# Cross-attention and a 16-expert feed-forward on 8 cores: four-row reciprocals, K weight in four column pieces, V bias moved behind the attention product, and a new order of the steps

## The chip, the cores and the metric

The kernel runs on all 8 cores of one Trainium2 chip. Each core takes one batch element: 1024 tokens of 512 features, and its context of the same shape. The metric is device time in microseconds (us) of the slowest core. Cores 0 to 3 sit on one die, cores 4 to 7 on the other. The cores do not talk to each other. Engines are named as in the profile: PE is TensorE (its weight loads are PEld), DVE is VectorE, ACT is ScalarE, POOL is GpSimd, SP is SyncE, which here only issues DMAs.

## The reference

```python
def _L0_xattn_ref(Q, K, V, Wq, bq, Wk, bk, Wv, bv, Wo, bo):   # Q: x normalised, K = V: context
    q = Q @ Wq + bq
    k = K @ Wk + bk
    v = V @ Wv + bv
    ...                                                       # 16 heads of 32
    scores = jnp.einsum('bhqd,bhkd->bhqk', q, k) / jnp.sqrt(jnp.float32(D_K))
    win = (rel >= -WINDOW) & (rel <= WINDOW)                  # WINDOW = 128
    scores = jnp.where(win[None, None], scores, NEG)
    probs = jax.nn.softmax(scores, axis=-1)
    out = jnp.einsum('bhqk,bhkd->bhqd', probs, v)
    ...
    return out @ Wo + bo

def _L0_ffn_ref(x, expert_sel, keys, values, route_scale):
    ...                                                       # sigmoid router, best 4 of 16, normed
    scores_all = jax.nn.relu(jnp.einsum('btd,edh->bteh', x, keys))
    values_all = jnp.einsum('bteh,ehv->btev', scores_all, values)
    ...
    out = (selected * sel_val[..., None]).sum(axis=2)

x = x + _L0_xattn_ref(_layernorm(x, axis=-1), ctx_1024, ctx_1024, ...)
x = x + _L0_ffn_ref(_layernorm(x, axis=-1), expert_sel, keys, values, route_scale)
```

A row of `probs` sums to one, so a bias on V adds the same vector to every row of `out`. That is why it can be added to V or to `out`.

## The kernel before

Every product of full precision is made of three PE passes over split numbers: an operand is rounded to a high part (ACT, names in `_hi`) and the rest is a low part (DVE or POOL, names in `_lo`). The passes are hi by hi, lo by hi and hi by lo (`PRODUCTS`).

The work of a core is a list of small steps. Each kind of step has a row of numbers in `TIMES`, its planned begins. All steps of all kinds are sorted by these numbers, and each engine runs its own steps in that order. So the table sets the order on every engine and nothing else. Semaphores make each step wait for its inputs and for its buffers. No engine passes over a waiting step.

The steps that matter here:

- `job`: one PSUM bank of the projections. `tc` and `tx` transpose a 128-token tile of the context and of the normalised x (8 of each, 4 PE transposes a tile). `k` and `q` project 128 of the 512 features (group g) of 512 tokens (half): 12 matmuls of 512 columns. `v` projects one 128-token tile to 512 features. A `k`, `q` or `v` job is cut into three `begin` parts of 4 matmuls, and other steps may stand between them. After a job, `round` on ACT makes its high part and `evac` on DVE its low part and frees the bank. Jobs after the first 24 all use bank 0, so each waits for the `evac` of the one before it.
- `weight`, `weight_lo`: the split of a half of a weight (1024 columns) by ACT, and then by DVE or POOL (`SPLIT_BY_DVE`). The K weight comes in two column halves.
- `ln_stats`, `ln_rstd`, `ln_apply`: the first layer norm, on DVE, POOL and DVE.
- The attention runs over 128 units (`u`): a group of 4 heads, a tile of 128 queries, a head. A unit's 128 queries see at most 384 keys (256 for the first and last tile). `score` (PE), `mask` (DVE, also the row's maximum), `exp` (ACT, also the row's sum), `invert` (DVE, the reciprocal of the sums of two units), `norm` (POOL, multiplies the row by its reciprocal), `turn` (PE, transposes the 128x128 blocks), `move` (ACT or DVE, copies them out of PSUM), `pv` (PE, probabilities by V). Ten units can be between `exp` and `turn` (`RING`). Scores of the first 64 units come in rows of four units (`score_rows`), the later ones read q and k from stacks that went through DRAM (`store`, `load_stack`).
- `o_hi`, `o_lo`: the split of the attention output of a group. `out`: the output projection. `res_bias` on POOL adds the output bias to x, which is loaded again for this (`load_res`). `out_evac` on DVE adds it to the product and frees the bank for the next `out`.
- `turn2`, `logits` and the router, then 32 runs over the experts (16 for each 512 tokens): `raw` (load), `split`, `split_lo`, `hidden` (12 matmuls), `act_hi`, `act_lo`, `value` (12 matmuls), `add` (DVE, weighs by the gate and adds to x). The first runs lie between the last attention steps. `final` stores a tile.

In the first microseconds SP issues, in this order: context tiles 0 and 1, K half 0, context tiles 2 and 3, K half 1, x (two loads), the K and Q biases, the rest of the context, and small tables. PE starts with `tc` 0 to 3 and then `k` jobs of groups 0 and 1. The `k` jobs of half 0 wait for the low part of `tc` 3, since each reads all four tiles.

Of the kernel before, what the change touches and what calls it, by code (L numbers as in the profile page):

```python
# [53 lines left out]
JOBS = STARTUP_JOBS + FILL_JOBS  # L54
JOBS_ON_TWO = 6
# [4 lines left out]
MOVED_BY_ACT = tuple(c == "1" for c in "11100101111110111111110110101001111011010101110101101111100101100111011101100111111111111111010101111011110101111100111111011111")  # L60

TIMES = {
        "job": (409, 455, 933, 983, 1232, 1325, 1416, 1507, 1597, 1688, 1779, 1894, 1940, 2033, 2124, 2286, 2471,
# [5 lines left out]
        "round": (487, 554, 1015, 1072, 1642, 1811, 1875, 1972, 2247, 2371, 2549, 2822, 2886, 3046, 3264, 3330, 3387,  # L69
        3629, 3904, 4278, 4712, 5351, 8441, 9076, 9392, 9714, 9973, 10239, 10817, 11504, 14242, 14942),  # L70
        "evac": (564, 633, 1082, 1151, 1755, 2009, 2083, 2152, 2332, 2459, 2616, 2946, 3019, 3113, 3340, 3414, 3483,
        3703, 4007, 4352, 4788, 5455, 5917, 6609, 6943, 7395, 7916, 8515, 9170, 9487, 9807, 10064, 10306, 10924,
        11586, 12196, 12848, 13668, 14339, 15035),
        "store": (1841, 2095, 2418, 3031, 4092, 4438, 4873, 5541, 11009, 11672, 14424, 15120),
# [133 lines left out]
        "logits": (17906, 26923),  # L208
        "logits_evac": (18213, 27229),
        "logits_turn": (18321, 27338),  # L210
        "router_exp": (18401, 27491),
        "route": (18437, 18978, 19349, 27747, 28251, 28934),
}

# [968 lines left out]
```

## Time and profile before

| | us |
|---|---|
| median of 3 runs | 410.35 |
| lowest and highest of them | 410.01 and 410.44 |
| profiled execution, its own time | 411.4 |
| span of its slowest core (core 4) | 409.3 |
| spans of the other cores | 404.6 to 407.2 |
| PE busy on core 4 | 385.1 (94% of the span) |
| DVE, ACT, POOL busy | 274.0, 205.7, 181.9 |

The span runs from the first to the last instruction of a core. The profiled execution's own time is 2.1 us longer than its longest span. The profile is of core 4. The busy time of PE says how long some matmul was in the array, and matmuls overlap, so two busy stretches can hold different amounts of work. What PE does is better read from the starts of its instructions.

### The profile page before, as it was taken

The page shows a single profiled execution, that of the slowest core. Times are in us where ns is not written, and L with a number is a line of the kernel's source. Part 1 is how long each engine was busy: PE and PEld are TensorE (multiplying, and loading weights), DVE is VectorE, ACT ScalarE, POOL GpSimd, SP SyncE. Part 2 cuts the span into 40 slices and gives each one's busy share as a digit, 9 for nine tenths or more (in the row PEclk, how much of TensorE's full clock was granted, in tenths as well). Part 3 has the DMA queues.
Part 4 walks back from the last instruction along what each step waited for, and adds up shares of the span by engine and source line. Part 5 has one row for each costly group of instructions (what it writes and reads, how often), then busy time and mean ns, then how long its engine had stood idle before and what let it go on. Part 6 is the DMA issues. An engine that isn't in the chain of part 4 may idle for free.

```text
span 409.3 us, 6998 instructions; the slowest of 8 cores (404.6 to 409.3 us)
## 1 busy us (share of the span) xinstructions
PE 385.1 (94%) x2212; PEld 297.4 (73%) x2212; DVE 274.0 (67%) x705; ACT 205.7 (50%) x505; POOL 181.9 (44%) x229
## 2 busy tenths in 40 slices
PE   2889979998999997999999999999999999999996
PEld 2678757665657765777777777887888888888884
DVE  3664767676757774777886845595986655556665
ACT  3254775567777786686776743123233333332220
POOL 1302274333343457834456586132654445445530
PEclk9999989999899998999999999999999999999999
DMA  7944442000357675734103061111333533332302
GB/s 195 261 149 117 158 117 87 2 2 2 96 136 183 141 203 143 215 83 94 51 28 103 7 201 53 51 51 54 103 104 93 192 101 103 103 103 81 100 0 103
DMA packets 38451, 42.69 MB, mean 104 GB/s; under 512 B 3328, under 2 KB 23808, under 8 KB 38416
## 3 DMA queue, kind: packets, MB, share of 16 engines
q1 hardware_dynamic: 37552, 40.68, 35.3%
q10 hardware_dynamic: 864, 1.57, 1.0%
q8 instruction: 18, 0.29, 0.3%
q14 instruction: 17, 0.14, 0.1%
HBM read 34.90 MB, written 6.82 MB: 102 GB/s over the span
## 4 chain that ended last, share of the span: by engine, by line
PE 87%; DMA 4%; DVE 3%; ACT 2%; issue 2%; POOL 1%; DVEq 0%; SPq 0%; ACTq 0%
PE bank L1132 21%; PE bank L1157 20%; PE bank L998 10%; PE bank L1055 9%; PE bank L1007 6%; PE bank L1094 6%; PE bank L1075 5%; PE bank L1039 3%; PE bank L1020 2%; DMA c_in<-ctx_dram 2%; DMA q_scratch<-q_stage 2%; PE bank L989 2%; PE bank L1112 1%; POOL wv_lo L650 1%; PE bank L1104 1%
## 5 line engine op out<-in xcount | busy, mean ns | idle before, releaser
L940 DVE SCALAR_TENSOR_TENSOR x<-bank,gates,x 128x512 f32<-128x512 f32 x128 | 90.8, 746 | 51.7 <-PE bank L1157 51.5
L664 POOL TENSOR_SCALAR probs<-probs,row_inv 128x384 f32<-128x384 f32 (+1 forms) x128 | 71.7, 574 | 83.5 <-DVE row_inv L858 83.2
L727 ACT ACTIVATE probs<-neg_scores,neg_max 128x384 f32<-128x384 f32 (+1 forms) x128 | 74.9, 589 | 10.3 <-DVE neg_max L849 10.1
L849 DVE CUSTOM_DVE_ANT_0 neg_scores<-bank,window 128x384 f32<-128x384 f32 (+1 forms) x128 | 63.7, 516 | 12.8 <-PE bank L1039 7.3
L682 POOL TENSOR_TENSOR values_lo<-raw_expert,values_hi 128x512 fp32r<-128x512 f32 x32 | 41.3, 1290 | 46.0 <-ACT values_hi L766 46.0
L1055 PE MATMUL bank<-ident,probs 128*128 128x128 f32 x352 | 55.8, 282 | 3.8 <-POOL probs L664 2.9
L509 ACT COPY probs_t<-bank 128x384 f32<-128x384 f32 (+1 forms) x94 | 40.3, 454 | 38.0 <-PE bank L1055 35.8
L682 POOL TENSOR_TENSOR keys_lo<-raw_expert,keys_hi 128x512 fp32r<-128x512 f32 x32 | 41.4, 1294 | 38.7 <-ACT keys_hi L766 38.7
L1055 PEld LDWEIGHTS bank<-ident,probs 128*128 128x128 f32 x352 | 41.9, 143 | 18.7 <-issue 11.0
L774 ACT ACTIVATE active_hi<-bank 128x512 fp32r<-128x512 f32 x32 | 19.1, 597 | 64.3 <-PE bank L1132 43.6
L1157 PE MATMUL bank<-values_hi,active_hi 128*128 128x512 f32 x128 | 51.1, 399 | 0.1
L1132 PE MATMUL bank<-x_t_hi,keys_hi 128*128 128x512 f32 x128 | 50.7, 396 | 0.0
L1157 PE MATMUL bank<-values_lo,active_hi 128*128 128x512 f32 x128 | 49.9, 390 | 0.0
L1132 PE MATMUL bank<-x_t_hi,keys_lo 128*128 128x512 f32 x128 | 49.9, 390 | 0.0
L1157 PE MATMUL bank<-values_hi,active_lo 128*128 128x512 f32 x128 | 49.9, 390 | 0.0
L1132 PE MATMUL bank<-x_t_lo,keys_hi 128*128 128x512 f32 x128 | 49.9, 390 | 0.0
L766 ACT CAST values_hi<-raw_expert 128x512 fp32r<-128x512 f32 x32 | 19.9, 622 | 33.3 <-PE bank L1157 33.3
L1157 PEld LDWEIGHTS bank<-values_hi,active_hi 128*128 128x128 f32 x128 | 24.0, 188 | 6.2 <-issue 0.9
L1132 PEld LDWEIGHTS bank<-x_t_hi,keys_hi 128*128 128x128 f32 x128 | 24.0, 188 | 5.3 <-issue 0.4
L1132 PEld LDWEIGHTS bank<-x_t_hi,keys_lo 128*128 128x128 f32 x128 | 24.0, 188 | 5.1
L1157 PEld LDWEIGHTS bank<-values_hi,active_lo 128*128 128x128 f32 x128 | 24.0, 188 | 5.1
L1132 PEld LDWEIGHTS bank<-x_t_lo,keys_hi 128*128 128x128 f32 x128 | 24.1, 188 | 4.4
(122 smaller groups left out, 651.5 us busy)
## 6 DMA issues: line engine op xcount, KB each, us to landing
raw_expert<-L_ffn_keys_dram SPq DMA_DIRECT2D x32, 256.0 KB, 2.8
raw_expert<-L_ffn_values_dram SPq DMA_DIRECT2D x32, 256.0 KB, 2.6
stack_k<-k_scratch SPq DMA_DIRECT2D x12, 320.0 KB, 8.1
stack_q<-q_scratch SPq DMA_DIRECT2D x12, 256.0 KB, 4.4
c_in<-ctx_dram SPq DMA_DIRECT2D x4, 512.0 KB, 9.5
x_in<-x_dram SPq DMA_DIRECT2D x4, 512.0 KB, 9.0
k_scratch<-k_stage SPq DMA_DIRECT2D x4, 512.0 KB, 3.6
q_scratch<-q_stage SPq DMA_DIRECT2D x4, 512.0 KB, 8.1
```

What stands on the lines that cost most here:

```text
L509: eng.copy(dst, src).then_inc(pt_by_act, 1)
L664: pool.tensor_scalar(p, p, row_inv[:, u % RING:u % RING + 1], 1.0, ALU.mult, ALU.mult).then_inc(normed, 1)
L682: pool.tensor_tensor(split_w[what][1][:, n % 2, :], raw_expert[number % NRAW][:], split_w[what][0][:, n % 2, :].bitcast(F32), ALU.subtract ...
L727: act.activation(probs[:, u % RING, lo:hi], neg_scores[:, u % NSM, lo:hi], ACT.Exp, bias=neg_max[:, u % RING:u % RING + 1], scale=-1.0, ac ...
L849: dve.tensor_tensor_reduce(out=neg_scores[:, u % NSM, lo:hi], in0=bank[score_ring(u)][:, lo:hi], in1=window[:, lo:hi], scale=-SCALE, scala ...
L940: dve.scalar_tensor_tensor(out=x2[blk][:, t, :], in0=bank[value_ring(n * TB + t)][:], scalar=gates[:, blk, t, e:e + 1], in1=x2[blk][:, t, ...
L998: last = pe.matmul(dst[:], w[q][a][:, c, g * P:g * P + P], x_t[s][:, c] if q == "q" else c_t[s][:, half * TB:half * TB + TB, c], start=(m ...
L1007: last = pe.matmul(dst[:], c_t[s][:, t, c], w["v"][a][:, c, :], start=(m == 0), stop=(m == 3 * C - 1))
L1055: last = pe.transpose(bank[turn_ring(u)][:, col:col + P], probs[:, u % RING, col:col + P], ident[:])
L1094: last = pe.matmul(out_bank[blk][:], o_t[a][c][:, t * P:t * P + P], w["o"][v][:, c, :], start=(m == 0), stop=(m == 3 * C - 1))
L1132: last = pe.matmul(hidden_bank[:], split_w["keys"][a][:, n % 2, c * P:c * P + P], x2_t[blk][s][:, c, :], start=(c == 0 and m == 0), stop=( ...
L1157: last = pe.matmul(bank[value_ring(number)][:], active[a][:, n % 2, t * P:t * P + P], split_w["values"][v][:, n % 2, :], start=(m == 0), s ...
```

## The change

1. `invert` makes the reciprocals of four units at once in place of two: 32 instructions for 64. The sums, maxima and reciprocals get 12 columns in place of 10. `norm` of the first unit of a four now waits for `exp` of the fourth.
2. The K weight is loaded and split in four pieces of 128 columns. Pieces 0 and 1 are loaded before context tiles 2 and 3, pieces 2 and 3 behind them. The K bias is loaded before x. The first two `k` jobs (groups 0 and 1 of half 0) are cut by token columns in place of by products: 12 matmuls of 256 columns over tiles 0 and 1, which can run before `tc` 2 and 3, and 12 of 256 columns over tiles 2 and 3. Of the K pieces, DVE makes the low part of 0, 1 and 3 and POOL that of 2.
3. V is copied out of PSUM without its bias (`v_copy`), two of the eight tiles by ACT. The bias is added in `o_hi` and `o_lo`, as a scalar of each partition. The 256 KB broadcast of the V bias is gone, and a 2 KB load stands in its place.
4. The low part of both O weight halves is made by POOL. Before, DVE made both.
5. The very last `value`, `add` and store are cut in two halves of 256 columns.
6. All of `TIMES`, and which engine does each `move`, is new.

```diff
-HALVES = (("k", 0), ("k", 1), ("q", 0), ("q", 1), ("v", 0), ("v", 1), ("o", 0), ("o", 1))
+PIECES = (("k", 0), ("k", 1), ("k", 2), ("k", 3), ("q", 0), ("q", 1), ("v", 0), ("v", 1), ("o", 0), ("o", 1))
-SPLIT_BY_DVE = (0, 2, 4, 6, 7)
+SPLIT_BY_DVE = (0, 1, 3, 4, 6)
+SUMS = 12
+INVERTED = 4
+EARLY_JOBS = JOBS[:6]
+EARLY = [("job", "tc", 0), ("job", "tc", 1), ("begin", "k", 0, 0, 0), ("begin", "k", 1, 0, 0), ("job", "tc", 2),
+         ("job", "tc", 3), ("job", "k", 0, 0), ("job", "k", 1, 0)]
+V_BY_ACT = tuple(c == "1" for c in "01100000")
 TIMES = {
-        "job": (409, 455, 933, 983, 1232, 1325, 1416, 1507, 1597, 1688, 1779, 1894, 1940, 2033, 2124, 2286, 2471,
...
-                        act.copy(o_t[0][st % GROUPS][:], o_bank[:]).then_inc(o_hi, 1)
+                        act.activation(o_t[0][st % GROUPS][:], o_bank[:], ACT.Identity,
+                                       bias=bias["v"][:, st % GROUPS:st % GROUPS + 1]).then_inc(o_hi, 1)
...
-                        dve.tensor_tensor(v_all[:, t, :], job_bank(args)[:], bias_v[:], ALU.add).then_inc(job_free, 1)
+                        dve.tensor_copy(v_all[:, t, :], job_bank(("v", t))[:]).then_inc(v_by_dve, 1)
...
-                        u = 2 * args[0]
-                        if u >= RING:
-                            dve.wait_ge(normed, u + 2 - RING)
-                        dve.wait_ge(exped, u + 2)
+                        u = INVERTED * args[0]
+                        if u >= SUMS:
+                            dve.wait_ge(normed, u + INVERTED - SUMS)
+                        dve.wait_ge(exped, u + INVERTED)
...
+                            if job in EARLY_JOBS:
+                                pe.wait_ge(job_free, nth("evac", turn, 2 * part + 1))
...
+                                cols, first, count = slice(part * 2 * P, part * 2 * P + 2 * P), 2 * part, 2
+                                mine = list(enumerate(terms))
```

Three places show what the new table does. The first is DVE at the start. Its first rows before, where `c_t` is the transposed context and `wk_lo` the low part of the K weight:

```order
3 L838 TENSOR_TENSOR c_t_lo<-bank,c_t_hi 128x512 [waits job_hi] x2
4 L794 TENSOR_TENSOR wk_lo<-raw_weight,wk_hi 128x4x256 [waits weight_hi]
5 L838 TENSOR_TENSOR c_t_lo<-bank,c_t_hi 128x512 [waits job_hi] x2
6 L810 BN_STATS ln_st<-x_in_52 128x6 [waits got_x0]
7 L811 BN_AGGR ln_mv<-ln_st 128x2 [waits ln_linked]
```

And now:

```order
3 L871 TENSOR_TENSOR c_t_lo<-bank,c_t_hi 128x512 [waits job_hi] x2
4 L829 TENSOR_TENSOR wk_lo<-raw_weight,wk_hi 128x4x128 [waits weight_hi] x2
5 L871 TENSOR_TENSOR c_t_lo<-bank,c_t_hi 128x512 [waits job_hi]
6 L829 TENSOR_TENSOR wk_lo<-raw_weight,wk_hi 128x4x128 [waits weight_hi]
7 L871 TENSOR_TENSOR c_t_lo<-bank,c_t_hi 128x512 [waits job_hi]
8 L845 BN_STATS ln_st<-x_in_52 128x6 [waits got_x0]
9 L846 BN_AGGR ln_mv<-ln_st 128x2 [waits ln_linked]
```

The layer norm of x still stands behind the low part of `tc` 3, and `tc` 3 itself now stands behind 24 matmuls on PE, where it stood before them. On DVE the two low parts of K (`kq`) now stand ahead of the first `ln_apply`.

The second place is PE at the four later x tiles, `tx` 4 to 7 (`x_in`). L989 and L1025 are the transposes of a `tx` job, L1039 and L1083 are `score_rows`, L1055 and L1099 are `turn`. Before:

```order
345 L1055 MATMUL bank<-ident,probs 128x128 [waits normed,pt_by_act]
346 L1055 MATMUL bank<-ident,probs 128x128
347 L989 MATMUL bank<-ident,x_in_67 128x128 [waits xn_ready,job_free]
348 L989 MATMUL bank<-ident,x_in_67 128x128 x3
349 L989 MATMUL bank<-ident,x_in_67 128x128 [waits xn_ready,job_free]
350 L989 MATMUL bank<-ident,x_in_67 128x128 x3
351 L1039 MATMUL bank<-kq 128x384 [waits masked] x4
352 L1039 MATMUL bank<-kq 128x384 x8
```

And now:

```order
362 L1042 MATMUL bank<-x_t_hi,wq_lo 128x512
363 L1083 MATMUL bank<-kq 128x384 [waits masked] x4
364 L1083 MATMUL bank<-kq 128x384 x8
365 L1025 MATMUL bank<-ident,x_in_66 128x128 [waits xn_ready,job_free]
366 L1025 MATMUL bank<-ident,x_in_66 128x128 x3
367 L1099 MATMUL bank<-ident,probs 128x128 [waits normed,pt_by_act]
368 L1099 MATMUL bank<-ident,probs 128x128
369 L1099 MATMUL bank<-ident,probs 128x128 [waits normed,pt_by_dve]
370 L1099 MATMUL bank<-ident,probs 128x128
```

Two more `turn` steps follow, then the next `tx`. So four `turn` steps now stand between the first two `tx` jobs, which stood back to back. The last `q` job of the first half (row 362) now ends one `score_rows` before the first of them. On DVE, the `invert` of those four units stands behind the low part of that `q` job.

The third place is POOL around the O weight and the reload of x (`x_0` is x with the output bias, L671 and L699). Before, DVE split the O weight and POOL had:

```order
29 L664 TENSOR_SCALAR probs<-probs,row_inv 128x384 [waits inverted] x24
30 L671 TENSOR_TENSOR x_0_106<-x_0_106,bias_o 128x512 [waits got_res0,got_const]
31 L671 TENSOR_TENSOR x_0_106<-x_0_106,bias_o 128x512 [waits got_res0]
32 L664 TENSOR_SCALAR probs<-probs,row_inv 128x256 [waits inverted]
33 L671 TENSOR_TENSOR x_0_106<-x_0_106,bias_o 128x512 [waits got_res0]
34 L682 TENSOR_TENSOR keys_lo<-raw_expert_94,keys_hi 128x512 [waits split_hi]
```

And now:

```order
29 L678 TENSOR_TENSOR wo_lo<-raw_weight,wo_hi 128x1024 [waits weight_hi]
30 L692 TENSOR_SCALAR probs<-probs,row_inv 128x384 [waits inverted] x4
31 L678 TENSOR_TENSOR wo_lo<-raw_weight,wo_hi 128x1024 [waits weight_hi]
32 L692 TENSOR_SCALAR probs<-probs,row_inv 128x384 [waits inverted] x8
33 L710 TENSOR_TENSOR keys_lo<-raw_expert_93,keys_hi 128x512 [waits split_hi]
34 L710 TENSOR_TENSOR keys_lo<-raw_expert_94,keys_hi 128x512 [waits split_hi]
35 L692 TENSOR_SCALAR probs<-probs,row_inv 128x256 [waits inverted] x4
36 L710 TENSOR_TENSOR values_lo<-raw_expert_95,values_hi 128x512 [waits split_hi]
37 L699 TENSOR_TENSOR x_0_105<-x_0_105,bias_o 128x512 [waits got_res0,got_const]
```

The four norms of tile 7 no longer stand behind the reloaded x. On SP, the reload is now issued behind the store of `q` group 2 to DRAM, where it was issued ahead of it.

## Rows read from the trace of the kernel before

**Rows 1.** Page: busy us, share of the span and instructions of each engine
```profile
PE 385.1 (94%) x2212; PEld 297.4 (73%) x2212; DVE 274.0 (67%) x705; ACT 205.7 (50%) x505; POOL 181.9 (44%) x229
```
**Rows 2.** Cores view: span of a core and its mean granted TensorE clock
```profile
core 4: 409.3 us, clock 0.987
```
**Rows 3.** PE in order of time: start us, us, engine, line, tiles, idle before
```profile
12.91 0.79 PE L998 MATMUL bank<-c_t_hi,wk_hi 128*128 128x512 f32 x1 [1.40 <-DVE c_t_lo L838]
13.50 0.63 PE L998 MATMUL bank<-c_t_lo,wk_hi 128*128 128x512 f32 x1
13.93 0.63 PE L998 MATMUL bank<-c_t_hi,wk_lo 128*128 128x512 f32 x1
...
16.48 0.40 PE L998 MATMUL bank<-c_t_hi,wk_lo 128*128 128x512 f32 x1
...
17.18 0.40 PE L998 MATMUL bank<-c_t_hi,wk_lo 128*128 128x512 f32 x1
17.41 0.39 PE L998 MATMUL bank<-c_t_hi,wk_hi 128*128 128x512 f32 x1
...
20.14 1.03 PE L989 MATMUL bank<-ident,x_in 128*128 128x128 f32 x8
...
29.37 1.04 PE L989 MATMUL bank<-ident,c_in 128*128 128x128 f32 x8
```
**Rows 4.** ACT in order of time, the start
```profile
8.21 1.04 ACT L698 CAST wk_hi<-raw_weight 128x1024 fp32r<-128x1024 f32 x1
10.69 0.58 ACT L717 CAST c_t_hi<-bank 128x512 fp32r<-128x512 f32 x1 [1.44 <-PE bank L989]
```
**Rows 5.** DVE in order of time, the start
```profile
8.29 0.69 DVE L838 TENSOR_TENSOR c_t_lo<-bank,c_t_hi 128x512 fp32r<-128x512 f32 x1 [0.16 <-ACT c_t_hi L717]
9.29 1.22 DVE L794 TENSOR_TENSOR wk_lo<-raw_weight,wk_hi 128x1024 fp32r<-128x1024 f32 x1 [0.30 <-ACT wk_hi L698]
...
13.10 0.70 DVE L810 BATCH_NORM_STATS2 ln_st<-x_in 128x6 f32<-128x512 f32 x1 [0.25 <-DMA x_in<-x_dram]
...
16.14 0.54 DVE L818 TENSOR_SCALAR x_in<-x_in,ln_mv,ln_rs 128x512 f32<-128x512 f32 x1
```
**Rows 6.** Windows of core 4: busy us of each engine, then clock, DMA share, GB/s
```profile
101.82:105.10 3.28, 3.28 (x15) 2.84 (x16) 2.58 (x8) 1.81 (x6) 1.44 (x3) 0.50 0.02 5
...
159.84:163.20 3.36, 3.36 (x9) 2.65 (x8) 1.13 (x4) 2.73 (x9) 3.36 (x5) 0.50 0.78 178
```
**Rows 7.** PE in order of time: pauses at the V weight, at V, at Q
```profile
57.12 0.50 PE L1007 MATMUL bank<-wv_hi,c_t_hi 128*128 128x512 f32 x1 [1.58 <-POOL wv_lo L650]
...
73.53 0.85 PE L1075 MATMUL bank<-probs_t,v_all 128*32 128x384 f32 x8 [0.44 <-DVE v_all L832]
...
115.20 0.50 PE L998 MATMUL bank<-x_t_hi,wq_hi 128*128 128x512 f32 x1 [0.48 <-DVE q_stage L823]
```
**Rows 8.** PE in order of time: pauses at the later x tiles
```profile
100.41 0.66 PE L989 MATMUL bank<-ident,x_in 128*128 128x128 f32 x4 [1.82 <-DVE x_t_lo L838]
...
106.38 0.66 PE L989 MATMUL bank<-ident,x_in 128*128 128x128 f32 x4 [0.90 <-DVE x_t_lo L838]
```
**Rows 9.** PE in order of time: pauses ahead of the output projection
```profile
147.36 0.52 PE L1055 MATMUL bank<-ident,probs 128*128 128x128 f32 x3 [0.84 <-POOL probs L664]
158.70 0.41 PE L1055 MATMUL bank<-ident,probs 128*128 128x128 f32 x2 [1.81 <-POOL probs L664]
```
**Rows 10.** POOL in order of time: low part of the V weight, norms, reloaded x
```profile
54.07 2.90 POOL L650 TENSOR_TENSOR wv_lo<-raw_weight,wv_hi 128x1024 fp32r<-128x1024 f32 x1 [0.39 <-ACT wv_hi L698]
...
145.11 2.11 POOL L664 TENSOR_SCALAR probs<-probs,row_inv 128x384 f32<-128x384 f32 x2 [5.07 <-DVE row_inv L858]
147.40 1.15 POOL L664 TENSOR_SCALAR probs<-probs,row_inv 128x384 f32<-128x384 f32 x2 [0.18 <-DVE row_inv L858]
...
155.59 2.50 POOL L671 TENSOR_TENSOR x<-x,bias_o 128x512 f32<-128x512 f32 x2 [2.50 <-DMA x<-x_dram]
```
**Rows 11.** DVE in order of time, the last three adds
```profile
404.50 2.06 DVE L940 SCALAR_TENSOR_TENSOR x<-bank,gates,x 128x512 f32<-128x512 f32 x3
```

More of the change, by code:

```diff
@@ L213 @@
+        "final": (31179, 31255, 31331, 31688, 39726, 39802, 39878, 39974),
+        "res_bias": (15643, 15774, 16426, 16845, 22885, 23015, 23144, 23533),
+        "out_evac": (15794, 16202, 16644, 17064, 23669, 24078, 24479, 24959),
[6 rows of a table added]
+        "logits": (18108, 25685),
+        "logits_evac": (18443, 25992),
+        "logits_turn": (18691, 26098),
+        "router_exp": (18759, 26154),
+        "route": (18858, 19402, 19951, 26182, 26746, 27426),
 }
@@ L416, in build_kernel, with wait_v @@
         jobs = [it[1:] for it in items if it[0] == "job"]
+        def wait_v(eng, t):
+            mine = V_BY_ACT[t]
+            eng.wait_ge(v_by_act if mine else v_by_dve, sum(by_act == mine for by_act in V_BY_ACT[:t + 1]))
         def wait_left(eng, number):
-            eng.wait_ge(job_free, nth("evac", *jobs[number]))
+            if jobs[number][0] == "v":
+                wait_v(eng, jobs[number][1])
+            else:
+                eng.wait_ge(job_free, nth("evac", *jobs[number]))
         def wait_last_job(eng, which):
@@ L511, in move_turned, with columns @@
                 eng.tensor_copy(dst, src).then_inc(pt_by_dve, 1)
+        def columns(n, t):
+            step = D // 2 if (n, t) == (RUNS - 1, TB - 1) else D
+            return [(part, slice(part * step, (part + 1) * step)) for part in range(D // step)]
         def stored_by_act(blk, t):
@@ L516, in store_out @@
         def store_out(eng, blk, t):
-            eng.wait_ge(added, nth("add", blk * NE + NE - 1, t))
-            eng.dma_start(out[0, (blk * TB + t) * P:(blk * TB + t + 1) * P, :], x2[blk][:, t, :]
-                          ).then_inc(out_stored, 16)
+            for part, cols in columns(blk * NE + NE - 1, t):
+                eng.wait_ge(added, nth("add", blk * NE + NE - 1, t) + part)
+                eng.dma_start(out[0, (blk * TB + t) * P:(blk * TB + t + 1) * P, cols], x2[blk][:, t, cols]
+                              ).then_inc(out_stored, 16)
         def raw_number(what, n):
@@ L571, in _ @@
                     elif kind == "load_weight":
-                        wait_weight_lo(sp, weight_number(*args) - 2)
+                        name, half = args
+                        earlier = (("k", 2 * half), ("k", 2 * half + 1)) if name == "q" else ((("q" if name == "v" else "v"), half),)
+                        for piece in earlier:
+                            wait_weight_lo(sp, weight_number(*piece))
                         if args[0] == "o":
@@ L1155, in _ @@
                                 wait_moved(pe, last_moved(UNITS - 1, by_act))
-                        for m, (a, v) in enumerate(PRODUCTS):
-                            last = pe.matmul(bank[value_ring(number)][:], active[a][:, n % 2, t * P:t * P + P],
-                                             split_w["values"][v][:, n % 2, :], start=(m == 0), stop=(m == 2))
-                        last.then_inc(value_done, 1)
+                        for part, cols in columns(n, t):
+                            if part:
+                                pe.wait_ge(added, earlier + part + 1)
+                            dst = bank[value_ring(number + part)][:, cols]
+                            for m, (a, v) in enumerate(PRODUCTS):
+                                last = pe.matmul(dst, active[a][:, n % 2, t * P:t * P + P], split_w["values"][v][:, n % 2, cols],
+                                                 start=(m == 0), stop=(m == 2))
+                            last.then_inc(value_done, 1)
 INPUTS = ["x", "ctx_1024", "L0_xattn_Wq", "L0_xattn_bq", "L0_xattn_Wk", "L0_xattn_bk", "L0_xattn_Wv", "L0_xattn_bv",
```

205 lines of the change are left out of this document (109 added, 96 removed), and 194 rows, old and new, of the table TIMES.

## The prediction

> **What bounds the kernel now.** I read the page first. PE is busy for 94% of the span and no other engine for more than 67% [rows 1]. So the time is the work of PE plus what PE loses, and the change leaves the work of PE nearly as it is: the same products, with 48 matmuls of 256 columns in place of 24 of 512 at the start, and three matmuls cut in two at the end. DVE, ACT and POOL matter only where PE stands still for them, and so does every edit of this change. I then read PE in order of time and looked for its pauses and for the matmuls that are paced at half clock.
>
> The pauses of core 4, the slowest [rows 2], are few. At the start PE waits for the low part of context tile 3, and its K matmuls begin at 12.91. They follow each other at 0.43 us until 16.48 and at 0.23 us from 17.18 on, which are the paces of 1.2 and 2.4 GHz [rows 3]. Later it pauses for the V weight (1.58), for V (0.44), for Q (0.48) [rows 7], for x tiles (1.82 and 0.90) [rows 8] and for normed rows (0.84 and 1.81) [rows 9]. The windows show the granted clock at half for about 3.4 us after some of these [rows 6]: such a fall costs up to 1.7 us of PE work.
>
> **The start (item 2 of the change).** Before, the x tiles follow the K matmuls at 20.14 and the fifth context tile comes at 29.37 [rows 3]. Now I chain it. ACT took up K half 0 at 8.21 with no pause [rows 4], and a piece of a quarter needs fewer bytes to land, so it is there. A cast of 512 columns takes 0.58 [rows 4]: 8.8. DVE is free of the second low part at 8.98 [rows 5] and a piece takes about half of 1.22 [rows 5]: the first K piece is ready at 9.6, and K starts at 9.7, 3.2 us earlier than at 12.91. This is the gain that the edit is worth at most.
>
> What gives it back: 256 columns take half of 0.43 at half clock and about 0.12 at full clock, half of 0.23. The clock came 3.55 us after K began [rows 3], so here at 13.25. Until then 17 of the 24 matmuls run, the other 7 take 0.8: 14.1. Only now do context tiles 2 and 3 follow, eight transposes in about 0.9: 15.0. Their two high parts have a K piece between them on ACT and their low parts one on DVE; after the first high part (15.3) come 0.58, 0.58 and then 0.69 on DVE, with the K piece hidden beside them: about 17.3, allowing for hand-overs and for DVE's own K piece. PE stands from 15.0 to 17.3. The second halves take 24 x 0.12 = 2.9: 20.2. Meanwhile DVE begins the layer norm at 17.3, not at 13.10. Three tiles of statistics took 16.14 - 13.10 = 3.04 [rows 5]: 20.35. Then stand the low parts of two K jobs at about 0.7 each and the first `ln_apply` at 0.54 [rows 5]: 22.3. PE stands from 20.2 to 22.3 and x tile 0 begins 2.2 us later than at 20.14. From there to the fifth context tile PE has 16 transposes, 24 matmuls of 0.23 and the small router transposes, 7.5 us in all, and the pause for x tile 3 that it had before is covered: 29.9 against 29.37. **Start: +0.5 us**, between -1.0 (if the clock rises at once and ACT and DVE keep up) and +1.5 (if all 24 matmuls are slow).
>
> **The clock in the start.** The two new pauses are 2.3 and 2.1 us. After the pause of 1.82 us at the x tiles [rows 8] the clock was at half from 101.82 on [rows 6]. If it falls at 17.3 the second halves take up to 1.5 us longer and the K low parts, which stand ahead of `ln_apply` on DVE, with them. Between 0 and +1.7; the nearest row is a shorter pause with a fall, so I take **+1.4**.
>
> **The V weight.** The chain is the same, two casts on ACT and then POOL, and PE fills it with five turns and a row of scores where it had four and a row: **0**.
>
> **V and Q (items 3 and 6).** The product that waited for V (0.44) now stands behind the next twelve matmuls, and Q's next job (0.48) behind a row of scores and two turns [rows 7]: **-0.9**, between -0.9 and 0. The bias itself costs nothing on PE: it rides in the two passes over the attention output.
>
> **The x tiles (place two).** Before, PE lost 1.82 + 0.90 = 2.7 here [rows 8]. Four turns, 0.9 us, now fill the first wait. But the first x tile now stands 0.8 us (a row of scores) behind the `q` job whose bank it needs, and the two passes that free it take 1.5: a pause of 0.7. The four turns need normed rows, whose reciprocal waits on DVE behind that same low part, so they come at POOL's pace of 0.5 us a unit, not at PE's 0.22: 0.8. Second x tile: 0.6. Third: a row of scores and two turns (1.4) against 1.8: 0.4. Fourth: two turns (0.65) against 1.8: 1.2. In all 3.7, **+1.0**, between -1.7 (the four turns fill and nothing new waits) and +2.3.
>
> **Before the output projection (place three).** At 155.59 POOL had stood 2.50 us for the reloaded x, then added two tiles, and only then normed the row that PE waited 1.81 us for [rows 9, 10]. Now four norms stand ahead of that add, and this pause goes. Behind it is the first `out_evac`, which needs the reloaded x and POOL's add: the reload is issued later, and I count 0.7 for it. The O weight costs POOL two passes, about 2.9 each like its pass over the V weight [rows 10], ahead of units 64 and 68; the second delays its turn by about 0.9. The 0.84 at 147.36 goes: that norm and the next took 2.11 us for two where two take 1.15 [rows 10], while DVE made the second O low part. So -2.65 + 1.6 = **-1.0**, between -2.65 and +1.0.
>
> The Trainium skill, SBUF — State Buffer, "SBUF: two separate sides", says that VectorE with two SBUF inputs and GpSimd take turns at one port pair, and the loser waits for the whole instruction. The long norm [rows 10] agrees. By that rule the 0.84 us goes with the move to POOL; if the norm was long for another reason it stays, and the sum is 0.8 higher.
>
> **Groups of four (item 1).** DVE issues 32 fewer tiny instructions, which hides behind PE since DVE has a third of the span free [rows 1]: 0. The price is that the first norm of four waits for two more `exp`. The table puts the turns later for it. The trace has no row for this. It is bounded by 0 and by the 0.84 at 147.36 [rows 9] twice or three times over, some 2 us; nearest are places where PE did not wait at all, so **+0.3**.
>
> **The end (item 5).** The last three adds took 2.06 us back to back [rows 11], so DVE, not PE, was last there. Halving the last add costs a second start and saves half its length before the last store: **0**, within 0.3.
>
> **Sum:** 0.5 + 1.4 + 0 - 0.9 + 1.0 - 1.0 + 0.3 + 0 = +1.3 us. On the profiled execution that is a span of 410.6 and a time of 412.7. That execution is 1.05 us above the median, and core 4 had a third clock fall at 159.84 [rows 6] that need not recur or vanish; on the median of 410.35 the same sum gives **411.6 us**.
>
> **The rivals.**
>
> *The pauses are spread thin and the clock stays up (faster).* The start's pauses do not cost clock (0 for +1.4), the x tiles cost what they did but in five short pauses in place of a long one, and the fall at 101.82 [rows 6], worth 1.6, goes. 0.5 + 0 - 0.9 - 1.6 - 1.0 + 0.3 = -2.7: 407.7. For it speaks that the longest single pause there would be 1.2 us. Against it speaks that the sum of pauses in that stretch grows. It decides at whether a pause of about 1.2 us, with others near, lets the clock fall. Chance 0.29, with all smaller gains.
>
> *Waits change place and nothing moves (same).* The start's clock holds but the x tiles behave as I forecast: 0.5 - 0.9 + 1.0 - 1.0 + 0.3 = -0.1: 410.3. Chance 0.24.
>
> *The four-row reciprocal starves the turns (slower by more).* Ten rows are in flight; four of them now wait together, so `exp` of later rows waits for turns that wait for norms. If each of the 32 groups costs PE 0.1 us, that is 3.2 in place of 0.3: 414.5. Against it: POOL has 56% of the span free [rows 1]. Chance 0.09.
>
> *My forecast*, slower by 0.9 to 3 us: chance 0.38.
>
> **Numbers.** About 0.2% (0.8 us) is what a measurement of this kernel can tell from no change. Slower by more: 0.38 + 0.09 = 0.47. Within: 0.24. Faster by more: 0.29. The range runs from the faster rival at 407.8 to 413.8, the forecast with the start at its worst (+1.0 more) and one more group wait of 1.2. The forecast's own range is 411.2 to 413.4.
>
> **What would show it.** Right: K matmuls begin near 9.7, the fifth context tile comes at 29.5 to 31.5, DVE's first statistics near 17, a PE pause of about 2 us ahead of x tile 0, a half-clock window near 17 to 21; several pauses of 0.4 to 1.2 us at the later x tiles; no pause for a norm behind `res_bias`. Wrong: if x tile 0 begins by 20.5, the start gains; if PE shows no new pause above 0.3 us between 85 and 110, the x tiles gain; if the pause at the output projection is as long as before, place three is misread. The forecast falls most easily with the clock, whose falls are worth as much as all the rest.

## The result, and the profile after

| | before | changed |
|---|---|---|
| median, us | 410.18 (409.4 to 410.44) | 417.24 (416.42 to 417.7) |
| ratio of the two, with its 95% interval | | 1.0168 (1.015 to 1.0185) |
| profiled execution, its own time | 411.4 | 416.42 |
| spans of its cores | 404.6 to 409.3 | 407.1 to 414.6 |

The change makes the kernel 7.1 us slower. Slower was forecast, but by 1.3 us, and 417.24 lies outside the range of 407.8 to 413.8. Over four executions the mean core has a span of 411.5 us and the slowest 415.4. For the kernel before, over 16 executions, these are 406.2 and 407.7. So some 5.3 us are lost on the mean core, and 2.4 more because the cores now differ by more. Executions in which the cores of one die ran at a lower clock and took 17 us or more longer are left out of every figure here.

The first part of the page of the changed kernel, which answers to [rows 1]. This page is of core 2:

```profile
PE 388.7 (94%) x2239; PEld 301.2 (73%) x2239; DVE 272.7 (66%) x683; ACT 200.8 (48%) x498; POOL 183.7 (44%) x231
```

PE is busy for the same 94% of a longer span: the busy share does not show the loss, since a matmul at half clock counts as busy. The cores view does (span, mean granted clock):

```profile
core 2: 414.6 us, clock 0.979
...
core 4: 413.6 us, clock 0.981
...
core 6: 407.1 us, clock 0.996
```

I follow core 4, as ahead of the prediction. PE of core 4 in order of time, the start, answers to [rows 3]:

```profile
9.89 0.55 PE L1042 MATMUL bank<-c_t_hi,wk_hi 128*128 128x256 f32 x1 [2.09 <-DVE wk_lo L829]
...
14.93 0.41 PE L1042 MATMUL bank<-c_t_hi,wk_lo 128*128 128x256 f32 x1
15.15 1.34 PE L1025 MATMUL bank<-ident,c_in 128*128 128x128 f32 x8
18.65 0.39 PE L1042 MATMUL bank<-c_t_hi,wk_hi 128*128 128x256 f32 x1 [2.16 <-DVE c_t_lo L871]
18.88 0.28 PE L1042 MATMUL bank<-c_t_lo,wk_hi 128*128 128x256 f32 x1
...
23.01 0.28 PE L1042 MATMUL bank<-c_t_hi,wk_lo 128*128 128x256 f32 x1
25.40 1.42 PE L1025 MATMUL bank<-ident,x_in 128*128 128x128 f32 x8 [2.11 <-DVE x_in L853]
26.47 0.78 PE L1042 MATMUL bank<-c_t_hi,wk_hi 128*128 128x512 f32 x1
27.04 0.63 PE L1042 MATMUL bank<-c_t_lo,wk_hi 128*128 128x512 f32 x1
...
34.82 1.03 PE L1025 MATMUL bank<-ident,c_in 128*128 128x128 f32 x8
```

K begins 3 us earlier, but all 24 early matmuls run at half clock: (14.93 - 9.89) / 23 = 0.22 us each (on six of the eight cores the pace doubled before the 24 were through, after 3.7 to 4.9 us). The two pauses of the prediction are there, 2.16 and 2.11 us, and the fifth context tile comes at 34.82, where it came at 29.37. The windows of core 4 (busy us of each engine, then clock, DMA share, GB/s) show two falls in the start, after each pause one. The trace has no record of the clock ahead of 15.8, so there the pace of the matmuls has to tell it:

```profile
15.80:19.20 3.40, 1.24 (x10) 1.00 (x9) 2.49 (x4) 1.59 (x3) 0.00 (x0) 1.00 0.90 278
19.20:22.60 3.40, 3.40 (x18) 3.40 (x17) 2.79 (x9) 0.69 (x1) 1.66 (x3) 0.50 0.62 214
22.60:26.00 3.40, 1.29 (x12) 1.08 (x11) 2.12 (x5) 0.69 (x1) 0.00 (x0) 1.00 0.61 202
26.00:29.40 3.40, 3.40 (x12) 2.82 (x11) 2.76 (x7) 1.17 (x2) 0.55 (x1) 0.50 0.05 16
...
60.10:67.00 6.90, 6.57 (x26) 4.79 (x26) 3.73 (x12) 3.96 (x14) 4.33 (x5) 0.51 0.43 96
```

The full clock is granted while PE mostly stands (1.24 of 3.40 us busy), and the half clock while it has work. Cores 0, 2, 3 and 5 have the same two falls; cores 1, 6 and 7 have only the second. The last row is the V weight: half clock for twice as long as on core 4 before:

```profile
57.40:60.80 3.40, 3.40 (x9) 2.63 (x8) 0.47 (x3) 1.88 (x8) 2.16 (x4) 0.50 0.92 204
```

In the changed kernel four cores have 6.8 us of half clock there, one has 3.4 and three have none. Before, four had 3.4 and four none.

DVE of core 4 shows what the second pause waited for:

```profile
17.91 0.68 DVE L871 TENSOR_TENSOR c_t_lo<-bank,c_t_hi 128x512 fp32r<-128x512 f32 x1
18.52 0.68 DVE L845 BATCH_NORM_STATS2 ln_st<-x_in 128x6 f32<-128x512 f32 x1
...
24.05 0.75 DVE L858 SCALAR_TENSOR_TENSOR kq<-bank,bias_k,kq 128x512 fp32r<-128x512 f32 x1 [1.28 <-ACT kq L737]
24.71 1.45 DVE L853 TENSOR_SCALAR x_in<-x_in,ln_mv,ln_rs 128x512 f32<-128x512 f32 x3
```

The last of the first three statistics were done at 21.6, but `ln_apply` stood behind the low parts of both K jobs. Next PE and then POOL of core 4 at the V weight:

```profile
57.33 1.08 PE L1099 MATMUL bank<-ident,probs 128*128 128x128 f32 x6 [0.71 <-POOL probs L692]
59.41 1.30 PE L1099 MATMUL bank<-ident,probs 128*128 128x128 f32 x6 [1.01 <-POOL probs L692]
62.30 0.77 PE L1051 MATMUL bank<-wv_hi,c_t_hi 128*128 128x512 f32 x1 [0.33 <-POOL wv_lo L678]
```
```profile
56.60 3.23 POOL L692 TENSOR_SCALAR probs<-probs,row_inv 128x384 f32<-128x384 f32 x4 [3.21 <-DVE row_inv L891]
59.80 2.36 POOL L678 TENSOR_TENSOR wv_lo<-raw_weight,wv_hi 128x1024 fp32r<-128x1024 f32 x1
```

POOL idles 3.21 us for the reciprocal of four rows, makes the four norms at one go, and the V weight stands behind them. PE waits for two of these norms and then 0.33 for the V weight, 2.05 in all. Before, core 4 waited 0.23, 0.56 and the 1.58 of [rows 7] there, 2.37 in all. So the pauses at the V weight are not longer on this core; the stretch at half clock behind them is. The four norms take 3.23 us, and beside them DVE makes its own low part of the V weight (DVE of core 4):

```profile
57.51 1.30 DVE L829 TENSOR_TENSOR wv_lo<-raw_weight,wv_hi 128x1024 fp32r<-128x1024 f32 x1
```

Four such norms took 2.28 us at 153.23, with no such pass beside them.

The later x tiles answer to [rows 8] (PE of core 4):

```profile
105.34 0.66 PE L1025 MATMUL bank<-ident,x_in 128*128 128x128 f32 x4 [0.83 <-DVE kq L858]
108.15 0.66 PE L1025 MATMUL bank<-ident,x_in 128*128 128x128 f32 x4 [0.26 <-DVE x_t_lo L871]
110.90 0.66 PE L1025 MATMUL bank<-ident,x_in 128*128 128x128 f32 x4 [0.34 <-DVE x_t_lo L871]
113.20 0.66 PE L1025 MATMUL bank<-ident,x_in 128*128 128x128 f32 x4 [0.99 <-DVE x_t_lo L871]
```

2.42 us in four pieces for 2.72 in two. The clock of core 4 stays full through them, here to 107.00, and in the records until 411.7:

```profile
101.00:107.00 6.00, 4.98 (x56) 2.65 (x48) 4.92 (x17) 4.34 (x11) 1.54 (x4) 1.00 0.01 4
```

By the clock in the records, seven of eight cores had a fall near 100 before. Now core 2 alone has one. The pauses of [rows 9] are gone too. So behind the start there are gains and losses, and the start is the first suspect.

### The profile page after: what moved, and what is told of

It reads as the page before. It is cut to its first block, busy times and chain, and to the rows that moved or that the text cites. A ratio compares the mean times of both kernels' runs of the same rounds, so it can differ in the third digit from the quotient of the medians.

```text
span 414.6 us, 7005 instructions; the slowest of 8 cores (407.1 to 414.6 us)
## 1 busy us (share of the span) xinstructions
PE 388.7 (94%) x2239; PEld 301.2 (73%) x2239; DVE 272.7 (66%) x683; ACT 200.8 (48%) x498; POOL 183.7 (44%) x231
## 4 chain that ended last, share of the span: by engine, by line
PE 89%; DVE 4%; ACT 2%; issue 2%; DMA 1%; POOL 1%; DVEq 0%; ACTq 0%
PE bank L1177 21%; PE bank L1206 21%; PE bank L1042 12%; PE bank L1099 8%; PE bank L1051 6%; PE bank L1119 6%; PE bank L1139 5%; PE bank L1025 2%; PE bank L1083 2%; PE bank L1064 2%; PE bank L1157 1%; DMA c_in<-ctx_dram 1%; POOL probs L692 1%; PE bank L1149 1%; DVE neg_scores L882 1%
## 5 line engine op out<-in xcount | busy, mean ns | idle before, releaser
L692 POOL TENSOR_SCALAR probs<-probs,row_inv 128x384 f32<-128x384 f32 (+1 forms) x128 | 70.4, 569 | 73.8 <-DVE row_inv L891 73.6
L1099 PE MATMUL bank<-ident,probs 128*128 128x128 f32 x352 | 55.2, 281 | 3.5 <-POOL probs L692 1.7
L1099 PEld LDWEIGHTS bank<-ident,probs 128*128 128x128 f32 x352 | 41.3, 142 | 18.8 <-issue 8.0
L526 ACT COPY probs_t<-bank 128x384 f32<-128x384 f32 (+1 forms) x83 | 35.6, 456 | 34.0 <-PE bank L1099 33.7
L528 DVE COPY probs_t<-bank 128x384 f32<-128x384 f32 (+1 forms) x45 | 23.0, 520 | 19.2 <-PE bank L1099 18.7
L1206 PEld LDWEIGHTS bank<-values_hi,active_hi 128*128 128x128 f32 x129 | 24.2, 188 | 7.6 <-issue 2.6
L1206 PEld LDWEIGHTS bank<-values_hi,active_lo 128*128 128x128 f32 x129 | 24.2, 188 | 5.1
L1206 PEld LDWEIGHTS bank<-values_lo,active_hi 128*128 128x128 f32 x129 | 24.3, 188 | 4.2
```

Source lines behind the costliest of these rows:

```text
L526: eng.copy(dst, src).then_inc(pt_by_act, 1)
L692: pool.tensor_scalar(p, p, row_inv[:, u % SUMS:u % SUMS + 1], 1.0, ALU.mult, ALU.mult).then_inc(normed, 1)
L1099: last = pe.transpose(bank[turn_ring(u)][:, col:col + P], probs[:, u % RING, col:col + P], ident[:])
L1206: last = pe.matmul(dst, active[a][:, n % 2, t * P:t * P + P], split_w["values"][v][:, n % 2, cols], start=(m == 0), stop=(m == 2))
```

## The experiments

Theory A: the start carries the loss, through its two pauses and the clock that falls after them. Rival B: the start is only late, and the loss lies behind it, in the groups of four and at the V weight. The results, with the kernel before measured beside each group of runs (median 409.24, 409.76 and 409.26 us). The three groups ran on three chips, and the kernel before had 410.18 beside the changed kernel, so runs of different groups are better compared by their ratios than by their medians:

| run | what | median, us | ratio to before, 95% interval |
|---|---|---|---|
| e1_old_start | changed, start order of before | 409.6 | 1.001 (0.9975 to 1.0044) |
| e2_new_start | before, with item 2 | 413.6 | 1.0088 (1.0063 to 1.0114) |
| e3a_stats | changed, statistics first | 415.19 | 1.0123 (1.0093 to 1.0152) |
| e3b_order | changed, tc 2 and 3 earlier | 411.6 | 1.005 (1.0025 to 1.0075) |
| e4_pairs | e1, reciprocals for two rows | 407.63 | 0.9958 (0.9943 to 0.9973) |
| e7_after_pairs | changed, reciprocals for two rows | 412.64 | 1.0071 (1.0051 to 1.0091) |
| e6_res_bias | before, POOL adds behind the norms | 412.36 | 1.0067 (1.0049 to 1.0086) |
| e8_before_early | before, early K in a better order | 409.95 | 1.0003 (0.9986 to 1.002) |
| e9_whole_end | e4, last value whole | 407.49 | 0.9952 (0.9934 to 0.9971) |
| e10_pairs_early | e4, early K in a better order | 407.29 | 0.9941 (0.9919 to 0.9964) |
| e11_o_on_pool | before, with item 4 | 412.81 | 1.0088 (1.0066 to 1.011) |

In the diffs, `MOVED` gives single steps another planned begin than `TIMES`, and so another place in the order.

**e1_old_start and e2_new_start: the start taken out, the start alone.** On the changed kernel:

```diff
-EARLY_JOBS = JOBS[:6]
-EARLY = [("job", "tc", 0), ("job", "tc", 1), ("begin", "k", 0, 0, 0), ...]
+EARLY_JOBS = ()
+EARLY = []
-        "job": (436, 482, 803, 950, 1097, 1141, 1453, 1604,
+        "job": (436, 482, 790, 800, 1383, 1403, 1453, 1560, 1580, 1604,
+MOVED = {("evac", "tc", 3): 1240, ("round", "tc", 3): 1200, ("weight", "k", 2): 1210, ("weight_lo", "k", 3): 1880,
+         ("ln_apply", 0): 1870, ("ln_apply", 1): 1950, ("ln_stats", 3): 1960, ("ln_rstd", 3): 1970}
```

> The changed kernel with the order of the start of before: all four context tiles first, then the two first K jobs cut by products, K weight still in four pieces. Theory A (the start with its two pauses of about 2.1 us and the clock that falls after them carries nearly the whole loss): K matmuls begin at 12.5 to 13.5, neither pause is there, the fifth context tile is transposed at 29 to 30.5 in place of 31 to 35, and the time is 411 us (410 to 412.5). Rival B (the loss lies behind the start, in the groups of four and the longer half-clock stretch at the V weight): the start is 4 us shorter but the time stays above 414.

Measured: 409.6, K from 12.7 to 14.9, no pause of 2 us behind it, the fifth context tile at 29.1 on the median core. That is 7.6 us under the changed kernel by the medians and 6.5 by the ratios, nearly all or all of the loss.

> The kernel before with item 2 of the change alone: K weight in four pieces, the two first K jobs cut by token columns, the start steps in the order of the changed kernel, all else as before. Theory A: the two pauses of 2.1 us appear, the fifth context tile comes 3 to 5 us later than before, and the time is 415.5 us (414 to 417.5). Rival B: within 1.5 us of before, 409 to 411.7.

Measured: 413.6. Both pauses appear with the same lengths (2.16 and 2.11), and it costs 3.6 us by the ratio (2.6 to 4.7). The expectation was 0.4 us or more too high: the start alone is not 7 us. Theory A holds for where the loss is, but nearly half of it needs something else from the changed kernel. Rival B as it stood is out, since e1 keeps all of the rest and shows no loss clear of noise.

**e3a_stats: the second pause.** DVE idled for 6.36 us ahead of context tile 2, so the statistics could go there:

```diff
+MOVED = {("ln_stats", 0): 1170, ("ln_stats", 1): 1180, ("ln_stats", 2): 1190, ("ln_rstd", 0): 1175,
+         ("ln_rstd", 1): 1185, ("ln_rstd", 2): 1195, ("ln_apply", 0): 1905}
```

> The changed kernel with the layer norm statistics of x tiles 0 to 2 ahead of context tiles 2 and 3 on DVE, and the first ln_apply ahead of the K low parts. DVE idles there for 6 us. If the order on DVE makes the second pause: the pause ahead of x tile 0 falls from 2.11 to under 0.4 us, x tile 0 comes 1.8 to 2.1 us earlier, the pause ahead of the second K halves stays at 2.16, and the time is 413.5 us (412.5 to 415), where the second clock fall of the start goes with the pause. If the second fall comes from the first pause as well, the gain is the pause alone: 415.2.

Measured: 415.19, but not as expected. DVE of core 4 waits for x first:

```profile
13.64 0.69 DVE L845 BATCH_NORM_STATS2 ln_st<-x_in 128x6 f32<-128x512 f32 x1 [3.56 <-DMA x_in<-x_dram]
...
16.67 0.68 DVE L871 TENSOR_TENSOR c_t_lo<-bank,c_t_hi 128x512 fp32r<-128x512 f32 x1
```

On core 6, where x comes later, the low parts of the context now stand behind the statistics and the first pause grows from 2.16 to 4.41. The second is still 1.67, for x tile 1, whose `ln_apply` I had left behind the K low parts. The expectation took the landing of x for granted.

**e3b_order: both pauses.**

```diff
+MOVED = {("job", "tc", 2): 940, ("job", "tc", 3): 945, ("round", "tc", 2): 950, ("round", "tc", 3): 960,
+         ("weight", "k", 2): 970, ("weight", "k", 3): 980, ("evac", "tc", 2): 1000, ("evac", "tc", 3): 1010,
+         ("weight_lo", "k", 3): 1880, ("ln_apply", 0): 1870}
```

> The changed kernel with the transposes of context tiles 2 and 3 behind the first of the two early K parts in place of the second, and the splits of K pieces 2 and 3 behind those tiles on ACT and DVE. The pause of 2.16 us is then filled by the second early K part, the statistics begin at about 15 in place of 18.5, and ln_apply(0) stands ahead of the K low parts. Expected: both pauses under 0.5 us, x tile 0 at 19.5 to 21, no clock fall between 18 and 30, fifth context tile at 28.5 to 30. By theory A the time is then 410.5 us (409 to 412); by rival B it stays above 413.

Measured: 411.6. PE of core 4:

```profile
18.69 0.63 PE L1025 MATMUL bank<-ident,x_in 128*128 128x128 f32 x4 [0.43 <-DVE x_in L853]
21.06 0.63 PE L1025 MATMUL bank<-ident,x_in 128*128 128x128 f32 x4 [1.75 <-DVE x_in L853]
```

The pause for the context is gone, the one for x tile 1 was missed again. Seven of eight cores have no fall in the start, and by the ratios 4.8 us of the loss are back with the early K products still in place; 2.0 are left. So most of the cost is not the split by token columns but the order around it.

**e4_pairs and e7_after_pairs: the groups of four.** On e1 and on the changed kernel, the reciprocal of a pair right behind its second `exp`:

```diff
-INVERTED = 4
+INVERTED = 2
-        "invert": (4690, 5168, 5928, 6529,
+        "invert": (4390, 4690, 4834, 5168, 5648, 5928, 5976, 6529,
```

> The run with the old start (e1_old_start, 409.6 us), and reciprocals again for two rows at a time: the pair's reciprocal is made as soon as its second exp is through, the places of all other steps stay. It prices the groups of four. If they cost what the prediction took (0.3 us), the time is 409.3 (408.6 to 410) and the two pauses for a norm ahead of the V weight (0.71 and 1.01 us) shrink by about a half. Rival (four rows starve the turns): at least 2 us faster, under 408. If a norm is never what comes last because of the group, 409.6 within 0.4.

Measured: 407.63, 2.0 us under e1 (2.1 by the ratios). That is the time of the rival, not the 409.3 expected, but not its mechanism, as follows.

> The changed kernel (417.2 us) with reciprocals for two rows at a time, start unchanged. The start costs 7.6 us in the changed kernel and 3.8 us when added to the kernel before. If the groups of four make that difference (their norms wait longer just ahead of the V weight, where the half-clock stretch is 6.8 us long on four cores in place of 3.4), this run is at 414 (413 to 415.5). If not, it stays at 416.5 to 417.5.

Measured: 412.64, 4.6 us under the changed kernel by the medians and 4.0 by the ratios, more than expected. POOL, then PE, of core 4 in e7 at the V weight:

```profile
54.97 1.14 POOL L692 TENSOR_SCALAR probs<-probs,row_inv 128x384 f32<-128x384 f32 x2 [2.90 <-DVE row_inv L891]
56.90 2.52 POOL L678 TENSOR_TENSOR wv_lo<-raw_weight,wv_hi 128x1024 fp32r<-128x1024 f32 x1 [0.79 <-ACT wv_hi L726]
```
```profile
57.24 0.93 PE L1099 MATMUL bank<-ident,probs 128*128 128x128 f32 x6 [1.18 <-ACT probs_t L526]
59.56 0.47 PE L1051 MATMUL bank<-wv_hi,c_t_hi 128*128 128x512 f32 x1 [0.66 <-DVE k_stage L858]
```

With pairs the first two norms are done before DVE's pass over the V weight (at 55.90 here), the V weight waits on POOL for ACT alone, and PE pauses 1.84 us. In the changed kernel it is 2.05 on core 4, and 2.81 (0.71, 1.01 and 1.09) on core 6, which kept the full clock there. What the place costs shows free of the clock between the fifth context tile and the first V product (34.82 and 62.30 in the changed kernel): 27.5 us on each of the eight cores of the changed kernel and of e1, and 26.4 on each of the eight of e7 and e4. So the place accounts for 1.1 us.

The clock is the likely cause of most of the rest: in the profiled executions the time at half clock between 45 and 80 us is 3.8 us a core in the changed kernel and 0.9 in e7, 3.0 in e1 and 1.7 in e4. Over all executions that were compared, the mean clock of the cores is 0.986 for the changed kernel, 0.993 for e7, 0.997 for e1 and 0.998 for e4. By the ratios pairs give 4.0 us in the changed kernel and 2.1 in e1, on the mean core 3.3 and 1.5. So each of the two edits seems to cost more where the other is. The intervals of the four ratios leave that extra between about 0 and 4 us, and its way through the clock is read from these records; no run holds the clock and varies the rest.

The stretches of the profiled executions, in us, as means over the eight cores:

| stretch | before | e2 | changed | e7 | e1 | e4 |
|---|---|---|---|---|---|---|
| first PE instruction to fifth context tile | 24.6 | 27.3 | 27.9 | 27.6 | 23.9 | 24.2 |
| from there to the first V product | 27.7 | 27.7 | 27.5 | 26.4 | 27.5 | 26.4 |
| from there to the end | 348.7 | 348.4 | 350.1 | 349.3 | 350.6 | 349.7 |

Two things stand in it that the medians hide. The new start costs 3.3 us on the mean core. And behind the first V product the new table gains nothing: the changed kernel is 1.4 us slower there than before, and e4 still 1.0. About 0.3 of that are two turns that stood ahead of V before (26 transposes for 20). Core 4, from which the terms of the prediction were read, had the longest last stretch of all before, 352.1, and has 351.3 now.

**e6_res_bias and e11_o_on_pool: place three on the kernel before.**

```diff
+MOVED = {("res_bias", 0, 0): 15341, ("res_bias", 0, 1): 15342, ("res_bias", 0, 2): 15646, ("res_bias", 0, 3): 15647}
```

> The kernel before, with one edit: on POOL the four adds of the output bias to the reloaded x stand behind the norms of units 76 to 79. It tests what the prediction gave for place three. Expected: the pause of 1.4 to 1.8 us of PE at about 158 is gone, 0.3 to 0.7 of it comes back at the second output projection, which waits for the bank; the time is 1.0 to 1.4 us under before, 408.6 (408.2 to 409.2). Rival: the first out_evac now waits longer for the add than PE waited for the norm, and the time is that of before within 0.4.

Measured: 412.36, 2.6 us slower, outside both cases. PE of core 4:

```profile
158.03 0.47 PE L1094 MATMUL bank<-wo_hi,o_t 128*128 128x512 f32 x1 [0.43 <-DVE q_stage L823]
169.05 0.52 PE L1055 MATMUL bank<-ident,probs 128*128 128x128 f32 x3 [1.89 <-POOL probs L664]
```

The pause of 1.81 for a norm went as expected, but of the other cores six had 0.5 to 1.6 us there before, and core 7 none. On all eight cores one of 1.9 us appeared eleven microseconds on: the adds now stand in a row with two split passes ahead of `norm` 80 to 84, and a turn comes to wait for those. The turn of unit 76 is 0.9 us earlier on the median core and that of unit 83 is 2.3 us later.

```diff
-SPLIT_BY_DVE = (0, 2, 4, 6, 7)
+SPLIT_BY_DVE = (0, 2, 4)
+MOVED = {("weight_lo", "o", 1): 13948}
```

> The kernel before with item 4 alone: both low parts of the O weight on POOL, the second behind the norm of unit 69. If the norm of 1.55 us came from the DVE pass beside it, norms 68 and 69 now take 1.15 together. The pass of 2.4 to 2.9 us on POOL then delays norms 70 and 71 by about 1.3, so that a pause of 0.5 to 1.5 us stands a turn later in place of the 0.84: time within 0.6 of before, 409.2 to 410.4. If the long norm had another cause, the norms stay at about 2.1 for two.

Measured: 412.81, outside the expectation. POOL of core 4:

```profile
142.59 2.39 POOL L650 TENSOR_TENSOR wo_lo<-raw_weight,wo_hi 128x1024 fp32r<-128x1024 f32 x1 [3.73 <-ACT wo_hi L698]
144.94 1.15 POOL L664 TENSOR_SCALAR probs<-probs,row_inv 128x384 f32<-128x384 f32 x2
146.06 2.38 POOL L650 TENSOR_TENSOR wo_lo<-raw_weight,wo_hi 128x1024 fp32r<-128x1024 f32 x1
148.41 2.27 POOL L664 TENSOR_SCALAR probs<-probs,row_inv 128x384 f32<-128x384 f32 x4
```

The two norms that took 2.11 [rows 10] take 1.15. In the kernel before, the second DVE pass stood beside them (DVE of core 4, before):

```profile
145.39 1.37 DVE L794 TENSOR_TENSOR wo_lo<-raw_weight,wo_hi 128x1024 fp32r<-128x1024 f32 x1
```

So their length did come from the DVE pass, as the Trainium skill has it (SBUF — State Buffer, "SBUF: two separate sides": the two engines take turns at one port pair). Each O pass takes 2.4 us on POOL, where 2.9 was taken. PE now waits 0.78 and 1.31 us behind the two passes, and the pause for a norm at 158 to 161 is still there, on other cores up to 2.7 us. Moving the pass without moving the turns is a loss. In the changed kernel the turns are moved as well, and there is no such pause.

**e8_before_early, e9_whole_end and e10_pairs_early.** e8 is e2 with the order of e3b and `("ln_apply", 1): 1950`. e10 is the changed kernel with both and with pairs. e9 is e4 with

```diff
-            step = D // 2 if (n, t) == (RUNS - 1, TB - 1) else D
+            step = D
```

> The kernel before with item 2 of the change, but the start in another order: the transposes of context tiles 2 and 3 between the two early K parts, K pieces 2 and 3 split behind those tiles, ln_apply 0 and 1 ahead of the K low parts that they stood behind. By the theory that the order of the start and not the early K products make the loss, PE has no pause over 1 us between 9 and 30, x tile 0 begins at 18 to 19.5 (20.65 before), the fifth context tile at 27.5 to 29 (29.9 before), and the time is 408.3 us (407.5 to 409.5), under both kernels. If early K products cost clock in themselves, it is at 411 or above, as the changed kernel with this order was (411.7).

Measured: 409.95, as before. The mean core gains 0.5 us (405.7 against 406.2), the slowest nothing.

> The run with the old start and reciprocals for pairs (e4_pairs, 407.63 us), with the very last value, add and store whole again. The prediction gave the split end nothing, within 0.3 us. If so, 407.6 (407.3 to 408). If halving the last add and its store brings the second half of the add and some of the store under the first, it is 0.3 to 0.6 slower, 408.1.

Measured: 407.49 against 407.63, nothing.

> The changed kernel with pairs and with the reordered start of e8_before_early (context tiles 2 and 3 between the two early K parts, ln_apply 0 and 1 ahead of the K low parts). If the early K products are worth the microsecond by which the fifth context tile comes earlier, it is 406.6 us (406 to 407.3), under e4_pairs with 407.63. If they only bring the pauses nearer and the clock takes it back, as in e8_before_early against the kernel before, it is 407.6 to 408.6.

Measured: 407.29, the fastest of all, 0.59% under before. The intervals of e9, e4 and e10 overlap, so the metric does not separate them. The mean core gains 1.1 us on e9 (403.8 against 404.9), the slowest 0.3 (405.4 against 405.7). Early K products pay on the mean core in the better order, but hardly in the metric.

## Why the prediction was wrong, step by step

- **What bounds the kernel: right.** PE and its pauses, and the clock.
- **The start's two pauses: right.** 2.3 and 2.1 us were worked out, 2.16 and 2.11 measured, and K began at 9.89 for 9.7. What failed is the time that PE takes between them. The prediction let the clock rise 3.55 us after K began, as in [rows 3]. On core 4 it rose only after all 24 matmuls: 5.3 us for 4.4.
- **"The clock in the start", +1.4 with an upper end of 1.7: the step that failed first.** It reckoned with one fall. On core 4 and four others each pause brought one, on core 4 at 19.2 and at 26.0; on the other three only the second did. Against the chain as predicted (29.9, and 31.3 with the clock term), the fifth context tile on core 4 came 3.5 us late: 0.2 for K's begin, 0.9 for the early matmuls, 0.3 for the low parts, 0.3 for the second halves, and 9.4 us in place of 7.6 from x tile 0 on, the second fall. The start was worth 5.4 us on core 4 and 3.7 on the median core. In the metric it was worth, by the ratios, 3.6 us (e2 against before), 4.6 (e7 against e4) and 6.5 (the changed kernel against e1), where 1.9 was forecast.
- **"Groups of four", +0.3 with some 2 us at most: the second step that failed.** By the ratios +2.1 without the new start and +4.0 with it. 1.1 of it is one place, the stretch ahead of V: POOL's four norms wait for the fourth `exp`, stand beside DVE's pass over the V weight, and POOL's own V pass stands behind them. The rest goes, as far as the records show, with the clock behind that place. The rival "the four-row reciprocal starves the turns" had the sign and nearly the size, but not the mechanism: it is no 0.1 us in each of 32 groups.
- **"The V weight: 0": right for the stretch, wrong for the clock behind it.** From the fifth context tile to V it is 27.5 us for 27.7. But PE's extra turn and row of scores did not fill the wait, as the working has it: the turns themselves waited for norms, and the pauses became 1.7 to 2.9 us for 2.4. And the term left out that the half clock behind them can be twice as long.
- **V and Q, -0.9: nearly.** The pause for V of 0.44 went. The one ahead of the Q and V jobs is now 0.31 at 128.75, so -0.6 for the two; a new one of 0.27 at 145.74 waits for a copy of V, which leaves -0.3.
- **The x tiles, +1.0: direction open.** 3.7 us of pauses were worked out, 2.42 came, and a wait of 0.81 at 95.6 for a copy by DVE that the sum did not have: 3.2 for 2.7. The fall at 101.8 went on seven cores to one, as the faster rival said. No run isolates this place.
- **Place three, -1.0: the pauses right, the gain not shown.** Both pauses of [rows 9] are gone. But e6 and e11 show that neither edit is a gain by itself: each costs 2.6 to 3.6 us on the kernel before. And the 1.81 was that of core 4; the others had 0 to 1.6. From the first V product to the end the mean core has lost 1.4 us.
- **The end, 0: right** (e9).
- **All of it but the start and the groups of four** was forecast at -0.9 and is -2.1 in the metric (e4 against before) and -1.3 on the mean core. The places were wrong: from the fifth context tile to V e4 gains 1.3 us, where nothing was forecast, and behind V it loses 1.0.
- **The range.** Its lower end is written as 407.8, where the rival's sum gives 407.7. Nothing hangs on it.

The sum went wrong in kind as well. It was made on one core and put on the median of the slowest core. The clock falls differ from core to core, and a kernel with more pauses spreads its cores: the slowest is 3.9 us over the mean in the changed kernel, 1.5 before and 1.0 in e4.

Open is what makes the same pauses let the clock fall on one core and not on another, why the stretch at half clock behind the V weight is twice as long on four cores of the changed kernel, and which steps of the new table cost the 1.4 us behind V. No run varied these alone.

## What to carry to other kernels

Work brought forward into a stretch where PE runs at half clock takes twice as long there (0.22 us for 0.12 a matmul here), and if it ends in a new pause the clock can fall again where the next work is (on five of eight cores behind the first pause, on all eight behind the second). Before moving work forward, chain by hand who stands behind it on every in-order engine, and price each new pause of about 2 us with a fall of its own. A reciprocal for more rows at once saves tiny instructions on an engine with room, and makes the next engine start its whole group late. Look for the one place where that engine has a long pass to make. Read the pauses of several cores before a term is taken from one: the slowest core of one execution has the longest pauses, and they need not be those of the others.

## What was not expected of the hardware

- The full clock came 3.7 to 6.0 us after the first K matmul on the eight cores of the changed kernel and 3.6 to 5.7 before. PE had K matmuls back to back until then; on two cores of the changed kernel the rise came only in the eight transposes behind them.
- In one execution of the changed kernel, behind nearly the same pauses at the V weight (0.7, 1.0 and up to 1.1 us), the clock was at half for 6.8 us on four cores, for 3.4 on one, and not at all on three.
- Four norms of 384 columns took 3.23 us at 56.60 on POOL, and 2.28 at 153.23 in the same execution. Beside the first DVE made a low part of the V weight (1.30 us, two inputs in SBUF), beside the second nothing of the kind. It fits the long norms of [rows 10]; no run varied it at this place.
